# Graph attention on one core: the softmax shift in two operations, and GpSimd's subtraction in two halves

## The diff under test

The shift was one fused operation on two SBUF inputs of 128x8 (the maxima and a constant array); it becomes a maximum over the eight columns (`top_of`) and an operation with one SBUF tensor, one per-row scalar and one immediate (`shift_of`). The constant array and its preparation go. In VectorE's slot, the first chunk's maximum now stands ahead of the mask conversion, mean and variance stand behind the last chunk, and the two small steps of the norm stand around the new maximum. On GpSimd the subtraction of the lower part is done in two halves of 1024 columns, and the load of the adjacency is issued between them and no longer ahead of the subtraction. The first shift is made after chunk 7 of its head in the start-up, not after chunk 8.

```diff
--- before.py
+++ after.py
@@ -24,7 +24,6 @@
 LIFT = 10.0
 STEP = 2
 WARM_BANKS = 6
-FARTHEST = 3.0e38
 FIRST_TILES = 3
 
 
@@ -77,8 +76,7 @@
         q_stage = dt_parts[:, :, :, :, :].rearrange("p h s b k -> p (h s b k)").rearrange("p (s k) -> p s k", s=2)
         adj_land = x_cols[:, :].bitcast(BF16).rearrange("p (s k) -> p s k", k=HALF)
         maxes = sb("maxes", [P, HEADS, CH], F32)
-        lifts = sb("lifts", [P, CH], F32)
-        lifted = sb("lifted", [P, CH], F32)
+        top = sb("top", [P, HEADS], F32)
         shift = sb("shift", [P, HEADS], F32)
         sums = sb("sums", [P, 2, HEADS, 2], F32)
         total = sb("total", [P, 2, HEADS], F32)
@@ -133,6 +131,7 @@
         masked = sem("masked")
         scored = sem("scored")
         scores_taken = sem("scores_taken")
+        tops_ready = sem("tops_ready")
         shifts_ready = sem("shifts_ready")
         probs_turn = sem("probs_turn")
         probs_send = sem("probs_send")
@@ -161,7 +160,7 @@
         stored = [sem(f"stored{i}") for i in range(2)]
 
         Q_COPIES = 16
-        SETUP_STEPS = 11
+        SETUP_STEPS = 10
         carrier = {name: sem(f"carrier_{name}") for name in ("DVE", "Pool", "SP")}
 
         def wait(eng, s, value):
@@ -297,11 +296,15 @@
                 wait_apart(pool, sent[h], 16 * tile)
                 nc.gpsimd.tensor_copy(d_parts[:, h, 0, :], rows[:, h, SEND_COLS]).then_inc(send_hi_ready, 1)
 
-            def lower_send(unit, h, tile):
-
-                wait_apart(pool, send_hi_ready, unit + 1)
-                nc.gpsimd.tensor_tensor(d_parts[:, h, 1, :], rows[:, h, SEND_COLS], d_parts[:, h, 0, :], ALU.subtract)\
-                  .then_inc(send_lo_ready, 1)
+            def lower_send(unit, h, part):
+
+                if part == 0:
+                    wait_apart(pool, send_hi_ready, unit + 1)
+                c = slice(part * HALF // 2, (part + 1) * HALF // 2)
+                sub = nc.gpsimd.tensor_tensor(d_parts[:, h, 1, c], rows[:, h, SEND_COLS][:, c], d_parts[:, h, 0, c],
+                                              ALU.subtract)
+                if part == 1:
+                    sub.then_inc(send_lo_ready, 1)
 
             def sum_up(tile, par):
 
@@ -327,7 +330,7 @@
             nc.gpsimd.affine_select(out=ident[:, :], in_=ident[:, :], compare_op=ALU.not_equal, fill=1.0,
                                     base=0, pattern=[[-1, P]], channel_multiplier=1).then_inc(ident_ready, 1)
             nc.gpsimd.memset(power[:, :], -0.5).then_inc(power_ready, 1)
-            pool.wait_ge(peaks_ready, X_LOADS + 3)
+            pool.wait_ge(peaks_ready, X_LOADS + 2)
             nc.gpsimd.partition_all_reduce(peaks_all[:, :], peaks[:, :], P, bass.bass_isa.ReduceOp.max)\
               .then_inc(peaks_shared, 1)
             load_first_adj(0)
@@ -340,6 +343,7 @@
             load_first_adj(1)
             upper_send(0, 0, 0)
             lower_send(0, 0, 0)
+            lower_send(0, 0, 1)
 
             def pair(p, last):
                 first = isinstance(p, int) and p == 0
@@ -355,12 +359,13 @@
                             inverse_deviation(tile - 2, r)
                     if not (last and k == 3):
                         upper_send(unit + 1, 1 - h, tile + h)
+                        lower_send(unit + 1, 1 - h, 0)
                     if h == 0 and not (first and r == 0) and not last:
                         load_adj(tile + 2, 1)
                     elif h == 1 and not (last or (isinstance(p, int) and p == PAIRS - 2 and r == 1)):
                         load_adj(tile + 3, 0)
                     if not (last and k == 3):
-                        lower_send(unit + 1, 1 - h, tile + h)
+                        lower_send(unit + 1, 1 - h, 1)
 
             pair(0, False)
             pair(1, False)
@@ -494,12 +499,16 @@
                                                scale=1.0, scalar=2 * MASKED, op0=ALU.add, op1=ALU.max,
                                                accum_out=maxes[:, h, j:j + 1]).then_inc(scores_taken, 1)
 
+            def top_of(unit, h):
+
+                wait_apart(dve, scores_taken, CH * (unit + 1))
+                nc.vector.tensor_reduce(top[:, h:h + 1], maxes[:, h, :], AX.X, ALU.max).then_inc(tops_ready, 1)
+
             def shift_of(unit, h):
 
-                wait_apart(dve, scores_taken, CH * (unit + 1))
-                nc.vector.tensor_tensor_reduce(out=lifted[:, :], in0=maxes[:, h, :], in1=lifts[:, :],
-                                               scale=neg_scale[:, :], scalar=FARTHEST, op0=ALU.add, op1=ALU.min,
-                                               accum_out=shift[:, h:h + 1]).then_inc(shifts_ready, 1)
+                wait_apart(dve, tops_ready, unit + 1)
+                nc.vector.tensor_scalar(shift[:, h:h + 1], top[:, h:h + 1], neg_scale[:, :], LIFT, ALU.mult, ALU.add)\
+                  .then_inc(shifts_ready, 1)
 
             def lower_turn(n, s):
                 dve.wait_ge(hi_ready, n + 1)
@@ -535,7 +544,6 @@
                 nc.vector.tensor_scalar(offset[:, par:par + 1], moments[:, par, 0:1], -1.0, rstd[:, par:par + 1],
                                         ALU.mult, ALU.mult).then_inc(offset_ready, 1)
 
-            nc.vector.memset(lifts[:, :], -LIFT * LIMIT ** 2 / SCALE).then_inc(peaks_ready, 1)
             nc.vector.memset(peaks[:, 7:8], 0.0).then_inc(peaks_ready, 1)
             per = TILES // X_LOADS * P
             for i in range(X_LOADS):
@@ -562,8 +570,6 @@
             nc.vector.tensor_scalar(factors[:, :], recip2[:, :], LIMIT, None, ALU.mult).then_inc(setup, 1)
             nc.vector.tensor_tensor(qk_pow2[:, :], pow2[:, 0:1], pow2[:, 1:2], ALU.mult).then_inc(setup, 1)
             dve.wait_ge(setup, 7)
-            nc.vector.tensor_scalar(lifts[:, :], lifts[:, :], recip2[:, 0:1], recip2[:, 1:2], ALU.mult, ALU.mult)\
-              .then_inc(setup, 1)
             nc.vector.tensor_scalar(exp_scale[:, :], qk_pow2[:, :], SCALE / LIMIT ** 2, None, ALU.mult).then_inc(setup, 1)
             nc.vector.tensor_scalar(neg_scale[:, :], qk_pow2[:, :], -SCALE / LIMIT ** 2, None, ALU.mult)\
               .then_inc(setup, 1)
@@ -592,8 +598,10 @@
                 else:
                     h, j = divmod(n, CH)
                     mask_max(n, h, 0, 0, j, None)
-                    if n == CH:
+                    if n == CH - 1:
+                        top_of(0, 0)
                         shift_of(0, 0)
+            top_of(1, 1)
             shift_of(1, 1)
 
             for part in range(2):
@@ -607,14 +615,14 @@
                         if not end:
                             mask_max(g + j, h, tile + 1, 1 - r, j, unit)
 
+                    take(0)
                     if h == 1 and not last:
                         mask_half(tile + 2, r, 0)
                     elif h == 0 and not (first and r == 0) and not (last and r == 1):
                         mask_half(tile + 1, 1 - r, 1)
                     if h == 0 and not first:
                         leaky(tile - 2)
-                    take(0)
-                    if h == 1:
+                    elif h == 1:
                         invert_sums(tile, r)
                     take(1)
                     if h == 1 and not first:
@@ -626,13 +634,15 @@
                     if h == 0 and not first:
                         statistics(tile - 2, r)
                     take(5)
+                    lower_turn(2 * unit + 1, 2 * k + 1)
+                    take(6)
+                    take(7)
                     if h == 0 and not first:
                         mean_variance(tile - 2, r)
-                    lower_turn(2 * unit + 1, 2 * k + 1)
-                    take(6)
+                    if not end:
+                        top_of(unit + 2, h)
                     if h == 0 and not first:
                         add_eps(tile - 2, r)
-                    take(7)
                     if not end:
                         shift_of(unit + 2, h)
```

## The computation

```python
def reference(x, adj, Wq, Wk, Wv, weightr, weightd, bias):   # x 4096x128 f32, adj 4096x4096 int32
    q = (x @ Wq).reshape(N, HEADS, DH)         # N 4096, HEADS 2, DH 64
    k = (x @ Wk).reshape(N, HEADS, DH)
    v = (x @ Wv).reshape(N, HEADS, DV)
    scores = jnp.einsum('nhd,mhd->hnm', q * SCALE, k)
    scores = jnp.where(adj[None, :, :] > 0, scores, NEG_INF)
    attn = jax.nn.softmax(scores, axis=-1)
    sat = jnp.einsum('hnm,mhd->nhd', attn, v).reshape(N, V_DIM)
    out = jnp.concatenate([sat[:SIZE_U] @ weightr, sat[SIZE_U:] @ weightd], axis=0)   # SIZE_U 2048
    out = jax.nn.leaky_relu(out + bias, negative_slope=0.01)
    return _layernorm(x + out, axis=-1)
```

## Baseline

| | before |
|---|---|
| time, median of 3 | 652.54 us (650.79 to 653.35) |
| profiled execution | 652.07 us, its span 650.4 us |
| TensorE matmul busy | 600.0 us (92%) |
| VectorE busy | 595.1 us (91%) |
| ScalarE busy | 460.3 us (71%) |
| GpSimd busy | 467.7 us (72%) |
| granted TensorE clock, mean | 0.985 |

### Profiler output for the unedited kernel

One profiled execution on the slowest core, in us unless ns is written; L12 is line 12 of the kernel. 1 busy time (PEld: TensorE's weight loads), 2 busy tenths in 40 slices (PEclk: granted clock), 3 DMA queues, 4 the chain that ended last, 5 costly groups with the idle time before them and its releaser, 6 DMA issues.

```text
span 650.4 us, 19450 instructions
## 1 busy us (share of the span) xinstructions
PE 600.0 (92%) x6530; PEld 437.9 (67%) x6530; DVE 595.1 (91%) x1568; ACT 460.3 (71%) x567; POOL 467.7 (72%) x294
## 2 busy tenths in 40 slices
PE   6987999999999999999999999999999999999983
PEld 4444677667666766677666766676667666776772
DVE  4798999999999999999999999999999999999951
ACT  4555777867777778777877777777777787778761
POOL 1125787778777877788778877787778777887760
PEclk9997999999999999999999999999999999999987
DMA  8999999999999999999999999999999999999661
GB/s 184 214 215 194 171 183 173 185 160 180 173 181 167 174 171 183 168 169 183 179 170 168 176 178 174 168 180 173 179 168 174 172 182 168 169 185 178 121 122 39
DMA packets 285251, 111.41 MB, mean 171 GB/s; under 512 B 266800, under 2 KB 275760, under 8 KB 284720
## 3 DMA queue, kind: packets, MB, share of 16 engines
q1 hardware_dynamic: 276448, 77.61, 63.5%
q0 software_dynamic: 8784, 33.56, 32.5%
HBM read 69.73 MB, written 2.10 MB: 110 GB/s over the span
## 4 chain that ended last, share of the span: by engine, by line
PE 58%; DVE 14%; issue 14%; DMA 9%; ACT 2%; DVEq 1%; POOL 1%; SPq 1%; POOLq 0%; ACTq 0%
PE ps L672 15%; PE ps L656 14%; PE ps L657 12%; DVE rows L493 8%; PE ps L673 8%; PE ps L666 6%; DMA dt_parts<-d_parts 4%; DMA q_lo<-dt_parts 2%; DVE maxes L493 1%; DMA mask<-in_adj_dram 1%; DMA x_rows<-in_x_dram 1%; PE ps L708 1%; PE ps L709 1%; DVE p_lo L506 1%; PE ps L752 1%
## 5 line engine op out<-in xcount | busy, mean ns | idle before, releaser
L493 DVE CUSTOM_DVE_ANT_0 rows<-ps,mask 128x512 f32<-128x512 f32 x512 | 338.4, 682 | 12.5 <-PE ps L657 10.6
L381 ACT ACTIVATE rows<-rows,shift,exp_scale 128x2048 f32<-128x2048 f32 x128 | 268.6, 2099 | 4.5 <-DVE shift L500 4.4
L303 POOL TENSOR_TENSOR d_parts<-rows,d_parts 128x2048 f16<-128x2048 f32 x64 | 261.9, 4093 | 1.8
L656 PE MATMUL ps<-k_split,q_hi 128*128 128x512 f16 x512 | 196.7, 384 | 28.5 <-DVE maxes L493 23.6
L387 ACT CAST p_hi<-ps 128x1024 f16<-128x1024 f32 x128 | 128.7, 1005 | 122.7 <-PE ps L666 122.7
L298 POOL CAST d_parts<-rows 128x2048 f16<-128x2048 f32 x64 | 120.9, 1889 | 104.6 <-ACT rows L381 97.3
L657 PE MATMUL ps<-k_split,q_lo 128*128 128x512 f16 x512 | 194.8, 380 | 0.0
L506 DVE TENSOR_TENSOR p_lo<-ps,p_hi 128x1024 f16<-128x1024 f32 x128 | 155.3, 1213 | 1.7 <-ACT p_hi L387 1.6
L666 PE MATMUL ps<-ident,rows 128*128 128x128 f32 x1024 | 135.8, 277 | 3.0 <-ACT rows L381 3.0
L666 PEld LDWEIGHTS ps<-ident,rows 128*128 128x128 f32 x1024 | 119.0, 142 | 21.8 <-ACT rows L381 2.7
L656 PEld LDWEIGHTS ps<-k_split,q_hi 128*128 (+1 forms) x512 | 49.9, 97 | 94.1 <-DVE maxes L493 75.7
(11 more groups left out here) (67 smaller groups left out, 458.4 us busy)
## 6 DMA issues: line engine op xcount, KB each, us to landing
x_cols<-in_adj_dram POOLq DMA_DIRECT2D x58, 512.0 KB, 6.3
mask<-in_adj_dram POOLq DMA_DIRECT2D x3, 1024.0 KB, 8.8
x_rows<-in_x_dram SPq DMA_DIRECT2D x4, 512.0 KB, 5.7
out_dram<-normed SPq DMA_DIRECT2D x32, 64.0 KB, 5.9
q_hi<-dt_parts SPq DMA_DIRECT2D x4, 256.0 KB, 11.8
q_lo<-dt_parts SPq DMA_DIRECT2D x4, 256.0 KB, 13.9
dt_parts<-d_parts SPq DMA_TRANSPOSE x64, 8.6
q_hi<-dt_parts SPq DMA_DIRECT2D x4, 192.0 KB, 5.2
```

What stands on the lines that cost most here:

```text
L303: nc.gpsimd.tensor_tensor(d_parts[:, h, 1, :], rows[:, h, SEND_COLS], d_parts[:, h, 0, :], ALU.subtract)\
L381: nc.scalar.activation(rows[:, h, c], rows[:, h, c], ACT.Exp, bias=shift[:, h:h + 1], scale=exp_scale[:, :], accum_out=sums[:, par, h, par ...
L493: nc.vector.tensor_tensor_reduce(out=rows[:, h, c], in0=ps[:, SCORE + j % 2, :], in1=mask[:, tile_par, c], scale=1.0, scalar=2 * MASKED, o ...
L656: nc.tensor.matmul(ps[:, SCORE + j % 2, :], q_hi[:, h, tile_cols], k_split[:, h, c], start=True, stop=False)
```

## Timing with the edit

New time over old: 1.0142, so slower.

| | before | changed |
|---|---|---|
| time, median | 652.74 us (650.79 to 653.35, 4 runs) | 662.48 us (658.28 to 663.4, 4 runs) |
| ratio to before, 95% interval | | 1.0142 [1.0093, 1.019] |
| span of the profiled execution | 650.4 us | 661.2 us |
| VectorE busy | 595.1 us | 581.2 us |
| TensorE matmul busy | 600.0 us | 592.4 us |

A forecast was written before the change was run, and what follows sets the result against it. VectorE was taken to set the 64 slots, TensorE close behind. The shift's 9 us plus 4 us for the earlier first maximum, minus 5 us, gave about 8 us: 652.5 to 645 us, range 635 to 654.

The forecast's parts named there:

- GpSimd's halves: GpSimd's subtraction in two halves: perhaps 0.1 us a slot, absorbed by over 1 us of idle before its cast.
- taking maximum 0 earlier is a gain (4 us): Slot opening: a score bank comes free 0.6 us sooner, removing part of the maxima's 12.5 us idle; taken as 4 us.
- The reading of the held shift: VectorE's fused shift, with two SBUF inputs, seems to sit until GpSimd's subtraction ends; small one-input operations do not.
- its value: Shift in VectorE's slot: 0.82 us removed, 0.68 us added, so 0.14 us x 64 = 9 us saved.
- 5 us off for all that might stand against it: Whole loop: TensorE and transfers near their limits, and a mask conversion may meet the subtraction's tail; minus 5 us.
- net 4 us: Two-operation shift: its 9 us saving less the 5 us allowed for what stands against it.
- VectorE at 91% busy: Main loop: VectorE sets the 64 slots of about 9.2 us, with TensorE close behind at 92%.
- The strongest counter-argument: VectorE's mask conversion waits for GpSimd's subtraction in most slots; 0.15 us x 64 more, 662 us; slower given 0.13.
- The fear that the transposing transfer is near its limit: Transposing transfer in each slot: lands in 8.6 us of about 9.2, leaving little more than half a microsecond.

## Afterwards

### Why the prediction was wrong

The prediction was 645 us, 8 us faster, with a range of 635 to 654; the changed kernel took 662.5 us against 652.7, 1.4% slower.

**Main cause.** Each of the 64 slots takes eight maxima of score chunks, 0 to 7. In the changed kernel the mask conversion stands between the maxima of chunks 0 and 1. TensorE writes scores into two banks in turn, so it may write chunk 3 only when maximum 1 is taken. In the changed kernel VectorE does maximum 0, then the mask conversion (0.69 us) and a small step, and only then maximum 1, and TensorE stands still for up to 0.81 us at that point. With the mask conversion moved behind maximum 1, and nothing else touched, the kernel took 650.4 us instead of 662.5: 12 us, more than the whole loss of 9.7 us. TensorE's idle before the first score product fell from 43.9 to 20.5 us, and the way from maximum 0 to maximum 3 from 2.90 to 2.71 us a slot, which is 12 us in 64 slots. With GpSimd's part of the change (two halves, the load between them) undone the time stayed at 662.3 us, so GpSimd's halves are not the cause.

**Step that failed first: taking maximum 0 earlier is a gain (4 us).** The prediction looked at the one score bank that comes free 0.6 us sooner. It does come free sooner: at the opening looked at, TensorE waits 0.19 us for it instead of 0.65. But the same mask conversion (0.69 us, 0.6 us from its start to the next operation's), once covered by the transposes that TensorE does at the end of a slot, was put where TensorE has nothing else to do, before the second bank. The sign of this term was wrong. With both the slot's opening (mask conversion ahead of maximum 0) and GpSimd's part put back, the kernel took 652.6 us; with GpSimd's part alone put back, 662.3 us. So the opening cost 9.7 us there. In these two kernels it brought maximum 0 forward by 0.56 us a slot and made the way from maximum 0 to 3 longer by 0.71 us.

**The reading of the held shift was right.** The prediction took the long shift for an operation that sits until GpSimd's subtraction is over. In the trace of the kernel before, 55 of the 57 fused shifts from 100 us on ended 0.02 to 0.04 us after a subtraction, and the two small operations that replace it took 162 and 214 ns, with no sign of being held. With the idle ahead of them they cost (13.7 + 10.3 + 5.2 + 5.5)/64 = 0.54 us a slot in the changed kernel, where 0.68 had been estimated and the fused one had cost 0.82; taken by themselves they saved more than the 0.14 us forecast. Where GpSimd's way from cast to the subtraction's end was made 0.38 us longer in the kernel before, the shift's mean rose from 659 to 853 ns, which is 12.4 of the 14.7 us that this cost (666.9 us against 652.2).

The Trainium skill, SBUF — State Buffer, section SBUF: two separate sides, says that VectorE and GpSimd share one pair of ports as an exclusive lock for a whole instruction, taken on VectorE's side by operations with two SBUF inputs and by those in a two-port mode. The ends 0.02 to 0.04 us behind the subtraction agree with it.

**But its value was wrong (9 us).** The prediction multiplied a saving of one operation by 64 and took 5 us off for all that might stand against it, a held mask conversion among it. Nothing of the net 4 us was measured. With the two-operation shift alone, in the old order, the kernel took 655.3 us, 0.6% slower than before. The mask conversion came next, earlier than before, and met the subtraction in its turn: its mean rose from 694 to 750 ns, and two conversions of the start-up took 6.3 us together instead of 1.3. The two operations also have two waits (16.2 us of idle in all against 10.2), and 5.7 us of idle appeared before the mask conversion, 0.44 us once in four slots. With mean and variance moved behind the last maximum and the first shift made one chunk earlier as well it was 652.6 us, no gain. Where a wait ends at another engine's end, as here, taking away the operation that waits only uncovers the next that must.

**VectorE does not set the slots alone.** The prediction began from VectorE at 91% busy, with TensorE close behind. The change took 13.9 us of busy time off VectorE (595.1 to 581.2), and the kernel grew longer. In the kernel before, the chain of work that ended last lay on TensorE for 58% of the span and on VectorE for 14%. So work saved on VectorE counts here only where TensorE waits for it.

**The strongest counter-argument named the right time by the wrong way, which is luck.** It said 662 us, from mask conversions held by the subtraction. In the changed kernel the conversion took 694 ns, as in the kernel before: with maximum 0 ahead of it, it starts when the subtraction is over. The mechanism is real elsewhere: with the old opening and the two-operation shift it took 780 ns with a whole subtraction (652.6 us), and 908 ns with GpSimd's halves (660.2 us).

The Trainium skill, SBUF — State Buffer, section Who interferes with whom, counts `tensor_scalar`, the mask conversion's operation, among those that can use both ports where their operands allow it, and says that `tensor_reduce` on this chip never contends. The 908 ns of the one and the steady 162 ns of the other agree. The shift's own `tensor_scalar`, on one column, stayed at 214 ns.

**GpSimd's halves: right for the changed kernel, wrong in its reason.** The prediction let about 0.1 us a slot be absorbed by GpSimd's idle time. In the changed kernel the halves indeed cost nothing (662.48 against 662.25 us without them). But idle time ahead of the cast does not absorb a later end of the subtraction where VectorE waits for that end: put alone into the kernel before, with the load between them, they cost 14.7 us, and 5.6 us with the load kept ahead of both. The load's new place, which the prediction put at nothing, was the larger part. The cast starts when ScalarE's exponentials are done, whatever GpSimd's idle time, so every bit of length shows at the end.

**The fear that the transposing transfer is near its limit had no ground.** It landed in 6.8 us in the changed kernel, against 8.6 before, and TensorE's waits for it stayed small (5.8 us of idle, before 3.6). In the faster kernel of 650.4 us it landed in 6.8 us too, with 3.2 us of idle.

**What stays open.** Put alone into the kernel before, the changed opening cost only 2.9 us (655.1 us against 652.2), with the two-operation shift and the moved small steps 9.7. The traces place the difference ahead of maximum 0: from maximum 0 to 3 a slot took 2.90 us in both, but the way from the last maximum to maximum 0 took 1.50 us with the fused shift and 1.67 us with the two operations, and VectorE's idle before the maxima was 17.1 us instead of 34.9. No run takes this apart further. Part of it is 0.70 us of idle before maximum 0 once in four slots, which is once per turn of the loop's body. The profile puts it down to TensorE. But the score that maximum 0 needs began its last product at 312.47 us with a length of 0.38 us, 0.74 us before the maximum started; in the slot two further on, the same distance was 0.31 us. So some 0.43 us belong to the turn of the loop, as much as stood before the mask conversion in the kernels with the old opening. Their cause was not tried.

### What to carry to other kernels

With two banks in turn between a writer and a reader, count what stands between successive reads at the point where the writer has no other work. There the 0.7 us filler cost 0.19 us a slot more than one read later, on average. Before moving an operation to free a buffer sooner, look at the next buffer as well. And when an instruction is stretched until another engine's instruction ends, it is a wait in disguise: removing it saves only up to the next instruction that must wait for the same end, and lengthening the other engine's work costs even if that engine has time to spare (GpSimd was 72% busy here).

### What the runs showed of the hardware

A held instruction shows no idle time: the profile counts it as busy, with a longer duration. The fused shift on 8 columns took 0.22 us where GpSimd was not at work and 0.91 us where it was held, and ended 0.02 to 0.04 us after GpSimd's subtraction. A mask conversion of 128x2048 in bfloat16 took 0.69 us free and 0.91 us on average in the kernel where it was held most. Held, it ended 0.55 to 0.57 us after GpSimd's subtraction (38 cases in one trace, 14 in another), so most of its own 0.69 us came after the hold.

GpSimd's subtraction splits almost without loss (4.09 us whole, 4.23 us as two back to back), but an operation that waits for its own predecessor on GpSimd starts 0.18 us later, unless something else, here the issue of a load, lies between them.

VectorE showed 0.44 us of idle before the first operation of the slot once in four slots where two short operations stood ahead of it, and none where the longer fused shift did.
